# Decoder layer: values product in two query halves, parts of Q and K stored in stack order, transfers reordered

### What is the reference?

```python
def _binlinear(x, W, b):
    alpha = mean(abs(W), axis=1, keepdims=True)
    return einsum('btc,oc->bto', x, alpha * sign(W)) + b
# H = 16 heads of DH = 16, B = 2, T = 1024
q, k, v = (split_heads(_binlinear(x, W, b)) for W, b in ((Wq, bq), (Wk, bk), (Wv, bv)))
att = softmax(einsum('bhtd,bhsd->bhts', q, k) * DH ** -0.5)
y = einsum('bhts,bhsd->bhtd', att, v).transpose(0, 2, 1, 3).reshape(B, T, C)
x = layernorm(x + _binlinear(y, Wp, bp))
x = layernorm(x + cross_attention(x, ctx, mask))     # weights Wq, Wk, Wv, Wo
x = layernorm(x + top2_of_8_experts(x))
```

### Which lines change?

- `values` is cut in two halves of 256 queries; each half goes behind one scores pair and one maximum tile, instead of the whole behind both.
- `qk_parts` now holds three pieces for each channel, in the order of the stack rows. A store of the leading part writes the two adjacent copies where the stack needs it twice; leading and remaining part are stored by DMAs of their own, and the first four pieces in two channel halves. A stack is loaded by 4 DMAs of 48 partitions instead of 12 of 16.
- SyncE's order: stack 0 is loaded after the first channel half of pieces 0 to 3, stack 1 after the second half, stack 2 behind the stores of piece 11, stack 3 after all stores. Q and K pieces alternate, and the tokens' halves follow.
- The four cross-attention weights are loaded during unit 2 and turned in unit 14 of the loop, with the copies on VectorE instead of ScalarE.
- Two projections go ahead of the maximum tiles of unit 0, the others and those of V are spread further apart.

```diff
-        qk_parts = dram("qk_parts", (2, 2, B, C, T), F32)
+        qk_parts = dram("qk_parts", (2, B, C, 3, T), F32)
...
+        cross_raw = big_f[:, pos[0]:pos[0] + 4 * CT * C].rearrange("p (m a c) -> p m a c", m=4, a=CT)
...
+        def stored_of(j):
+
+            return 16 * sum(4 if i < 4 else 2 for i in range(j % STAGED, j + 1, STAGED))
...
-        STACK_LOADS = 2 * 2 * 3 * 16
+        STACK_LOADS = 2 * 2 * 16
...
-            for m, w in enumerate(cross_w):
-                sp.dma_start(w_raw[:, 4 + m], w.rearrange("(a p) c -> p a c", p=P)).then_inc(ld_cross_w, 16)
...
-            def store_parts(j):
-                b, o, m, ch = j // 8, j // 4 % 2, j // 2 % 2, j % 2
-                if j < 8:
+            def store_part(j, part, c0, c1):
+                b, o, ch, m = j // 8, j // 4 % 2, j // 2 % 2, j % 2
+                if part == 0:
+                    sp.wait_ge(hi_done, j + 1)
+                elif j < 8:
                     sp.wait_ge(lo_done, j + 1)
                 else:
                     sp.wait_ge(late_lo, j - 7)
-                sp.dma_start(qk_parts[m, :, b, o * P:(o + 1) * P, ch * HALF:(ch + 1) * HALF].rearrange("j o t -> o j t"),
-                             stage[:, j % STAGED].bitcast(F32)).then_inc(part_stored[j % STAGED], 16)
+                to, n = (m, 2) if part == 0 else (2 - 2 * m, 1)
+                sp.dma_start(qk_parts[m, b, o * P + c0:o * P + c1, to:to + n, ch * HALF:(ch + 1) * HALF],
+                             stage[c0:c1, j % STAGED, part].bitcast(F32).unsqueeze(1).broadcast_to([c1 - c0, n, HALF])
+                             ).then_inc(part_stored[j % STAGED], 16)
 
             def parts_there(j0):
 
                 for j in range(j0, j0 + 4):
-                    sp.wait_ge(part_stored[j % STAGED], 16 * (j // STAGED + 1))
-
-            by_block = qk_parts.rearrange("m j b (g p s d) t -> m j (b g) s d p t", g=NG, p=2, s=2)
+                    sp.wait_ge(part_stored[j % STAGED], stored_of(j))
+
+            by_block = qk_parts.rearrange("m b (g p s d) j t -> m (b g) s (d j) p t", g=NG, p=2, s=2)
 
             def load_stacks(n):
 
-                for m, parts in ((0, (0, 0, 1)), (1, (1, 0, 0))):
-                    for j, part in enumerate(parts):
-                        for s in range(2):
-                            row = 64 * s + DH * j
-                            sp.dma_start(stacks[row:row + DH, n % SLOTS, m].bitcast(F32), by_block[m, part, n, s]
-                                         ).then_inc(stack_loaded[n % SLOTS], 16)
+                for m in range(2):
+                    for s in range(2):
+                        sp.dma_start(stacks[64 * s:64 * s + STACK, n % SLOTS, m].bitcast(F32), by_block[m, n, s]
+                                     ).then_inc(stack_loaded[n % SLOTS], 16)
 
             def move_rows(v):
 
@@ -358,15 +365,27 @@
                     sp.dma_start(stacks[row:row + 2, n % SLOTS, 0, :, q * HALF:(q + 1) * HALF].bitcast(F32),
                                  shift_rows[q].rearrange("(j s p t) c -> s j p (t c)", j=2, s=2, p=2)[s]).then_inc(rows_loaded[q], 16)
 
-            for j in range(4):
-                store_parts(j)
-            parts_there(0)
-            load_stacks(0)
-            load_stacks(1)
+            for c0 in (0, 64):
+                for j in range(4):
+                    store_part(j, 0, c0, c0 + 64)
+                    if j >= 1:
+                        store_part(j - 1, 1, c0, c0 + 64)
+                store_part(3, 1, c0, c0 + 64)
+                if c0 == 0:
+                    for j in range(4):
+                        sp.wait_ge(part_stored[j], 32)
+                else:
+                    parts_there(0)
+                load_stacks(c0 // 64)
             for j in range(4, 8):
-                store_parts(j)
-            parts_there(4)
-            load_stacks(2)
+                store_part(j, 0, 0, P)
+                store_part(j, 1, 0, P)
+            for j in range(8, 16):
+                store_part(j, 0, 0, P)
+                store_part(j, 1, 0, P)
+                if j == 11:
+                    parts_there(4)
+                    load_stacks(2)
             load_stacks(3)
             sp.wait_ge(s_ones, 1)
             for s in range(2):
@@ -374,13 +393,14 @@
                 for n in range(SLOTS):
                     sp.dma_start(stacks[row:row + 2, n, 1].rearrange("r p (i t) -> r (p i) t", t=512).bitcast(F32),
                                  ones_row.unsqueeze(1).broadcast_to([2, 4, 512])).then_inc(ones_loaded, 16)
-            for j in range(8, 16):
-                store_parts(j)
             parts_there(8)
             parts_there(12)
             move_rows(0)
             for u in range(UNITS - 1):
                 n = u // 2
+                if u == 2:
+                    for m, w in enumerate(cross_w):
+                        sp.dma_start(cross_raw[:, m], w.rearrange("(a p) c -> p a c", p=P)).then_inc(ld_cross_w, 16)
                 if u % 2 == 0 and 1 <= n and n + 3 < BLOCKS:
                     sp.wait_ge(pv_done, 16 * n)
                     load_stacks(n + 3)
...
-                o, m = j // 4 % 2, j // 2 % 2
+                o, m = j // 4 % 2, j % 2
...
-                    act.wait_ge(part_stored[j % STAGED], 16 * (j // STAGED))
+                    act.wait_ge(part_stored[j % STAGED], stored_of(j - STAGED))
...
-            for k in range(12, 16):
-                act.wait_ge(t_ready, k + 1)
-                nc.scalar.copy(wt[:, k - 11], psum[:, 4 + (k - 11) % 4, :].rearrange("p (a o) -> p a o", a=CT)).then_inc(t_evac, 1)
...
+            for m in range(4):
+                dve.wait_ge(cross_turned, m + 1)
+                nc.vector.tensor_copy(wt[:, 1 + m], psum[:, m % 2, :].rearrange("p (a o) -> p a o", a=CT)).then_inc(cross_kept, 1)
...
             def project_qk(j):
-                b, o, m, ch = j // 8, j // 4 % 2, j // 2 % 2, j % 2
+                b, o, ch, m = j // 8, j // 4 % 2, j // 2 % 2, j % 2
...
+            project_qk(8)
+            project_qk(9)
...
-            def values(u, kt):
+            def values(u, kt, z):
                 n = u // 2
                 b, g = n // NG, n % NG
                 pe.wait_ge(exp_done, u * 32 + (4 * kt + 4))
                 if kt == 0 and u >= 1:
                     pe.wait_ge(o_copied, u)
+                cols = slice(z * HALF // 2, (z + 1) * HALF // 2)
                 for h in range(G):
                     at = (G * g + h) * VW
-                    mm = pe.matmul(psum[32 * h:32 * h + 32, O_BANK, :], v_res[:, b * TB + kt, at:at + 32],
-                                   probs[:, kt % 2 * G + h, :], start=(kt == 0), stop=(kt == TB - 1))
-                mm.then_inc(pv_done, 1)
+                    mm = pe.matmul(psum[32 * h:32 * h + 32, O_BANK, cols], v_res[:, b * TB + kt, at:at + 32],
+                                   probs[:, kt % 2 * G + h, cols], start=(kt == 0 and z == 0), stop=(kt == TB - 1 and z == 1))
+                if z == 1:
+                    mm.then_inc(pv_done, 1)
 
             pe.wait_ge(x_lo, 8)
             for i in range(TILES):
                 max_tile(0, i)
-                if i % 2 == 1:
-                    project_qk(8 + i // 2)
+                if i in (1, 4, 6, 9, 12, 14):
+                    project_qk(10 + (1, 4, 6, 9, 12, 14).index(i))
             for i in range(TILES):
                 if i == AHEAD:
                     shift_tile(0)
                 max_tile(1, i)
-                if i % 2 == 1 and i < 8:
-                    project_v(4 + i // 2)
-                if i == 8:
+                if i % 3 == 1 and i < 12:
+                    project_v(4 + i // 3)
+                if i == 12:
                     pe.wait_ge(s_bin, 1)
                     weight_turn(11, wp_bin)
-                if i == 9:
-                    pe.wait_ge(ld_cross_w, 16 * 4)
-                if 9 <= i < 13:
-                    weight_turn(3 + i, w_raw[:, i - 5])
-                if i == 13:
+                if i == 14:
                     fold_bias()
+
+            def cross_turn(m):
+                pe.wait_ge(ld_cross_w, 16 * 4)
+                if m < 2:
+                    pe.wait_ge(sm_free, max_slot(UNITS - 1, TILES - 1) + 1)
+                else:
+                    pe.wait_ge(cross_kept, m - 1)
+                for a in range(CT):
+                    for o in range(CT):
+                        mm = pe.transpose(psum[:, m % 2, (a * CT + o) * P:(a * CT + o + 1) * P],
+                                          cross_raw[:, m, o, a * P:(a + 1) * P], ident[:])
+                mm.then_inc(cross_turned, 1)
 
             def context(step):
 
                 if step == 0:
                     pe.wait_ge(sm_free, shift_slot(UNITS - 1) + 1)
+                    pe.wait_ge(cross_kept, 4)
                     pe.wait_ge(ld_ctx, 16 * (B + 3))
                     for a in range(CT):
                         for b in range(B):
@@ -1325,7 +1355,7 @@
                 mm.then_inc(c_ready, 1)
 
```

(34 more changed lines are left out.)

### What did one profiled run look like?

The page is one execution under the profiler, slowest core; times in us unless marked ns, Lnnn a source line. Parts: engine busy times, 40 slices in busy tenths (PEclk is TensorE's granted clock), DMA queues, the critical chain, the costliest instruction groups (busy, mean ns, idle before and its releaser), DMA issues.

```text
span 891.8 us, 14067 instructions
## 1 busy us (share of the span) xinstructions
PE 698.7 (78%) x4303; PEld 390.4 (44%) x4304; DVE 575.6 (65%) x1062; ACT 473.7 (53%) x931; POOL 179.9 (20%) x273
## 2 busy tenths in 40 slices
PE   6491888888888888888888899998971499999920
PEld 5350422222222222222222465555661499999920
DVE  5580688888888888888700466775576155555526
ACT  6231267777777777777755675555550122222226
POOL 1021130000000000000010035443137233333323
PEclk9775589999999999999956999999985699999975
DMA  8999000305040410000070000000624122222244
GB/s 275 143 188 227 31 2 2 73 3 72 3 73 3 60 16 3 1 2 2 3 224 14 1 1 1 1 1 1 197 89 151 64 72 71 70 70 70 65 149 154
DMA packets 42006, 58.99 MB, mean 66 GB/s; under 512 B 8711, under 2 KB 30145, under 8 KB 41825
## 3 DMA queue, kind: packets, MB, share of 16 engines
q1 hardware_dynamic: 36640, 48.46, 22.4%
q0 software_dynamic: 3408, 9.34, 2.9%
q10 hardware_dynamic: 1904, 0.53, 0.3%
HBM read 37.03 MB, written 21.14 MB: 65 GB/s over the span
## 4 chain that ended last, share of the span: by engine, by line
PE 66%; ACT 12%; DMA 5%; issue 5%; DVE 5%; SPq 4%; POOL 3%; ACTq 1%; POOLq 0%; DVEq 0%
PE psum L1280 15%; PE psum L1268 14%; ACT xt L647 9%; PE psum L1530 8%; PE psum L1540 8%; PE psum L1237 4%; DMA qk_parts<-stage 4%; PE psum L1467 3%; PE psum L1402 2%; SPq L347 2%; PE psum L1364 2%; PE psum L1478 2%; POOL x_sorted L531 2%; PE psum L1426 1%; PE psum L1253 1%
## 5 line engine op out<-in xcount | busy, mean ns | idle before, releaser
L822 DVE TENSOR_REDUCE stat<-psum 128x2 f32<-128x1024 f32 x256 | 308.4, 1224 | 61.1 <-PE psum L1237 59.8
L647 ACT ACTIVATE xt<-psum 128x512 f32<-128x512 f32 x512 | 278.0, 595 | 111.0 <-PE psum L1268 98.5
L1268 PE MATMUL psum<-stacks 50*128 50x512 f32 x512 | 134.4, 522 | 66.5 <-ACT xt L647 63.7
L1268 PEld LDWEIGHTS psum<-stacks 50*128 50x128 f32 x512 | 49.9, 191 | 223.5 <-ACT xt L647 202.1
L1280 PE MATMUL psum<-xt,big 128*32 128x512 f32 x1024 | 145.0, 640 | 0.2 <-ACT xt L647 0.2
L1237 PE MATMUL psum<-stacks 48*128 48x512 f32 x512 | 110.2, 432 | 10.1 <-DMA stacks<-qk_parts 8.9
L1530 PEld LDWEIGHTS psum<-xt,v_ring 128*128 128x128 f32 x624 | 77.3, 195 | 3.7 <-issue 1.8
L1530 PE MATMUL psum<-xt,v_ring 128*128 128x128 f32 x624 | 77.8, 279 | 1.1 <-ACT xt L731 0.6
L731 ACT COPY xt<-psum 128x256 f32<-128x256 f32 x39 | 14.5, 372 | 117.3 <-PE psum L1518 117.3
L1540 PE MATMUL psum<-big,xt 128*128 x312 | 74.2, 381 | 0.3 <-issue 0.3
L490 POOL TENSOR_TENSOR mparts<-peak,minus_one 128x16 fp32r<-128x16 f32 x16 | 3.5, 221 | 331.0 <-DVE peak L825 331.0
(11 more groups left out here) (184 smaller groups left out, 885.9 us busy)
## 6 DMA issues: line engine op xcount, KB each, us to landing
stacks<-qk_parts SPq DMA_DIRECT2D x96, 128.0 KB, 6.6
qk_parts<-stage SPq DMA_DIRECT2D x16, 512.0 KB, 13.8
big<-in_L_ffn_W SPq DMA_DIRECT2D x16, 512.0 KB, 8.2
xt<-x_sorted SPq DMA_DIRECT2D x39, 129.0 KB, 2.1
big<-y_token SPq DMA_DIRECT2D x6, 512.0 KB, 8.1
x_ext<-in_x SPq DMA_DIRECT2D x4, 512.0 KB, 8.0
out<-x_ext SPq DMA_DIRECT2D x16, 128.0 KB, 1.7
x_sorted<-big SPq DMA_DIRECT2D x8, 129.0 KB, 3.1
```

The costliest lines, as they stand in the source:

```text
L647: nc.scalar.activation(probs[:, kt % 2 * G + h, :], psum[:, st_bank(i), :], ACT.Exp, scale=SCALE).then_inc(exp_done, 1)
L822: nc.vector.reduce_max(out_, psum[:, 2 * (k % 2):2 * (k % 2) + 2, :], AX).then_inc(sm_free, 1)
L1268: mm = pe.matmul(psum[:, st_bank(i + s), :], stacks[rows_, n % SLOTS, 1, p, kt * P:(kt + 1) * P], stacks[rows_, n % SLOTS, 0, p, q * HALF: ...
```

### How long did it take before?

| | |
|---|---|
| time, median of 3 | 890.01 us (882.59 to 896.38) |
| profiled execution | 893.59 us, span 891.8 us |
| PE matmul busy | 698.7 us, 78% |
| DVE busy | 575.6 us, 65% |
| ACT busy | 473.7 us, 53% |
| POOL busy | 179.9 us, 20% |
| DMA moved | 58.99 MB, mean 66 GB/s |

### Faster or slower?

New time over old: 0.944, so faster.

The changed kernel takes 839.8 us (median of 4 runs, 836.88 to 842.82) against 892.73 us (4 runs, 882.59 to 896.38) for the kernel before: a ratio of 0.944, 95% interval 0.934 to 0.954. A run more than 1.5% above the fastest of its kernel is a slow one, and the ratios leave such runs out. 842 us had been forecast. The total was met, two of its terms were not.

A forecast was written before the change was run, and what follows sets the result against it. No engine was full in the main loop; DVE's work was the floor, with PE overhead from twice the matmuls keeping the unit above it. Terms: 890 - 28 - 24 + 4 = 842 us, range 818 to 866.

The forecast's parts named there:

- The forecast of the unit: Main loop: halved values product evens score-pair spacing, unit falls from 23.6 to 21.6 us, 28 us gained over 14 units.
- The step that failed in the last two units: Unit 14 and last two units: returning turns and overhead of halves, with PE the limit at the slower clock, lose 4 us.
- The step that failed ahead of the loop: Before the loop: reordered loads remove most of 20 us idle from 60 to 80 us, four turns leave; 24 us gained.
- The case made for a slower kernel: Stores at 134 GB/s add 31 us, issue-bound halves 1 us in each of 16 units: 917 us; slower by over 2% 0.03.

### Why was the prediction right?

**The main cause.** The time fell because the values product no longer stands whole between two score pairs. Behind a pair, ScalarE has two exponentials of 0.57 us each to do, and the three PSUM banks for scores hold little more than one pair; a block of 1.07 us on TensorE therefore left ScalarE without input for 0.58 us in each key tile. In halves of 256 queries the pairs come every 1.23 us and a unit of the loop falls from 23.7 to 20.85 us: 37.4 us over 13 units. With this edit alone, made in the kernel before, the time was 840.95 us, against 839.8 us with the whole change. With the whole change but the product unsplit it was 871.59 us. With the halves kept but issued together behind both pairs it was 871.98 us and the unit 23.7 us: the place does it, not the size.

**The forecast of the unit was right in mechanism and too careful in size.** It put the unit at 21.6 us, because twice the matmuls were to cost about 1 us of TensorE's time. Measured: 20.85 us. TensorE's busy time per unit rose by (266.95 - 258.81) / 13 = 0.6 us, and 16 half matmuls on end took the same 1.07 us as 8 whole ones. 28 us were forecast, 37.4 us came over 13 units. TensorE is now busy for 98% of the loop and VectorE for 96% (260.35 of 271.1 us), so that neither has much left; the forecast had taken VectorE's work as the floor.

**The step that failed in the last two units.** The forecast took the low clock there as given and booked a loss of 4 us. Instead these units went from 56.8 to 42.2 us. In the kernel before, the granted clock fell from 1.00 (2.4 GHz) to 0.50 (1.2 GHz) at about 445 us, soon after the last maximum tiles, and the mean of the stretch was 0.69; after the change it stayed at 1.00:

```profile
440.00:445.00 5.00, 3.69 (x26) 0.87 (x22) 1.80 (x3) 4.22 (x9) 0.66 (x3) 1.00 0.00 0
445.00:450.00 5.00, 4.64 (x17) 1.62 (x17) 0.87 (x3) 1.83 (x5) 0.00 (x0) 0.50 0.00 0
```

The turns moved into unit 14 are not what did it: with the halves alone and no turns there, the stretch took 40.6 us, also at 1.00. How much is the clock and how much the spacing can be bounded: with both halves behind the second pair the stretch took 46.7 us at 1.00, with the whole product 55.6 us at 0.79. So the spacing is worth about 4.5 us (46.7 - 42.2), and the rest of the 14.6 us, about 10 us, goes with the clock. It was low there in both traces with the whole product and at 1.00 in all six with halves, wherever these stood. Why is open, and so is whether it falls in every run of the whole product: the one traced with the changed transfers took 884.88 us, three others 870.83 to 879.49 us.

**The step that failed ahead of the loop.** 24 us were forecast from the earlier stacks and the later loads of stacks 2 and 3, read from 20 us in which the engines stood idle. The loop began 12.5 us sooner, and its first stretch then took 9.4 us more, so 3 us were left. The moved transfers gained hardly anything: with the halves alone, on the old transfers, the loop began at 105.6 us and its first stretch took 31.5 us, and the whole time was 840.95 us against 839.8 us. Two things stand against the gain. First, the clock: TensorE waited for VectorE and was busy for 2.11 of 4 us before 72 us, then the granted clock fell to 0.50 and came back only at about 132 us, so that unit 0 ran at a mean of 0.53, its score pairs and values back to back on TensorE:

```profile
68.00:72.00 4.00, 2.11 (x12) 1.29 (x12) 4.00 (x5) 0.59 (x1) 1.24 (x4) 1.00 1.04 226
72.00:76.00 4.00, 3.85 (x13) 2.46 (x13) 2.64 (x4) 0.59 (x1) 0.00 (x0) 0.50 1.01 226
```

With each of the first 32 maximum tiles computed twice, which adds nothing but work for TensorE, the clock was 0.98 instead of 0.58 from 68 to 92 us, the first stretch of the loop took 31.5 us instead of 40.5 us, and the whole kernel 828.91 us, 11 us less than the changed kernel (9 us if each is set against the kernel before in its own series). By the Trainium skill, page "TensorE: Matmul & The Clock Gate", section "HAM oscillation — how this bites in real kernels", work behind a wait of TensorE can start at the throttled rate; the trace agrees, as the loop began at a clock of 0.50 even in that kernel, behind a wait for the rows of unit 0 in which TensorE was busy for 0.76 of 4 us.

How much of the 9.4 us belongs to the kernel and how much to this one execution is open. In two variants of the changed kernel with the same instructions up to the loop (the product whole, and both halves behind the second pair) the clock was at 0.50 from 52 to 68 us, where it was at 1.00 in the changed kernel, the loop began at 98.7 and 97.5 us, and the first stretch took 34.3 and 31.1 us.

Second, the layout: three stored pieces instead of two add 4.2 MB ahead of the loop. With the old layout and its 16-partition loads put back in the changed kernel the time was 829.79 us, 10 us less, and the loop began at 90.9 us instead of 95.7 us. The forecast had named these bytes without giving them a price of their own in its sum. Nor did the 48-partition loads pay for them: they cut SyncE's issue of a stack from 5.4 to 1.7 us, but the transfer hardly ran faster. The queue's packets, their MB and the share of the 16 engines' time that they took, in 20 us of the loop with one stack load, before and after:

```profile
q1 hardware_dynamic: 636, 1.61, 52.4%
```

```profile
q1 hardware_dynamic: 508, 1.61, 46.3%
```

The same bytes took 13% more of the engines' time with the old loads. In slices of that stretch the old loads moved mostly 131 to 156 GB/s and the new ones mostly 147 to 205 GB/s, while from 56 to 60 us in the changed kernel, behind stores of 64 and 128 partitions, the DMA engines moved 407 GB/s. By the Trainium skill, page "SBUF — State Buffer", section "Door 1: The DMA port swizzle", the rate follows the number of ports that the partitions reach, and partitions 32 apart share one. By that rule 48 partitions reach twice as many ports as 16, not three times as many; the trace shows much less than twice the rate.

The remedies against the two, more work for TensorE and the old layout, were not run together, so it is not known whether their gains add.

**So the right total was partly chance.** The loop gave about 28 us more than forecast (37.4 + 14.6 = 52 us against 28 - 4 = 24 us), and everything ahead of it and in its first unit gave 21 us less (3 us against 24 us). The case made for a slower kernel (stores at 134 GB/s, halves bound by issue) was wrong in both its conditions: the DMA engines moved up to 408 GB/s while the parts were stored, and the halves added 0.6 us of TensorE's busy time per unit, which still became 2.85 us shorter.

### What carries over to other kernels?

Where three engines work in a ring with few buffers, look at the spacing of the work that feeds the next engine, not only at busy shares: a block that is longer than what the downstream engine has in hand leaves it idle however small its share is, and cutting the block and spreading the pieces costs little. Before crediting an earlier start, read the granted clock of the stretch that is moved: a start that comes sooner at half the clock can give most of it back. Compare such a stretch in more than one trace: here it took 31.1 to 40.5 us in kernels that are the same up to its start, while 13 units of the loop took about 271 us in all five kernels with the halves spread. Price each added byte ahead of the first dependent work separately from the reordering that it is meant to help.

### What did the runs show of the hardware that was not expected?

- Work that computes nothing new made the kernel faster: 64 more matmuls ahead of the loop, and 828.91 us instead of 839.8 us. The granted clock was 0.98 instead of 0.58 from 68 to 92 us; by what path that shortened the kernel is not shown in full.
- From 100 to 132 us of the changed kernel TensorE was busy all the time and the granted clock was still 0.50. With both halves behind the second pair it was at 1.00 from 108 to 112 us, with TensorE busy for 3.55 of 4 us. Rows of the changed kernel:

```profile
100.00:110.00 10.00, 10.00 (x59) 3.12 (x57) 6.22 (x6) 4.97 (x10) 4.29 (x7) 0.50 0.01 3
110.00:120.00 10.00, 10.00 (x56) 3.33 (x60) 5.33 (x6) 5.03 (x10) 0.00 (x0) 0.50 0.01 2
...
128.00:132.00 4.00, 4.00 (x24) 1.40 (x24) 2.63 (x3) 2.12 (x4) 0.66 (x3) 0.50 0.00 0
```

- Matmuls with 32 columns of weights, 16 of 256 elements on end, took 1.07 us, just as 8 of 512: cutting them cost nothing while they stood together, and about 0.04 us for each half (0.57 us from its start to that of the next scores pair, against half of 1.07 us) when other matmuls stood between.
